# Pair products of the first layer laid out by field and copy, loaded in 128-partition pieces over two queues, with five extra products ahead of the first tile

### What does this kernel compute?

```python
def _cin_forward(x, Ws, bs):          # x: [512, 32, 16]
    x0 = x; h = x; xs = []
    for i in range(3):
        B, F, E = x0.shape
        G = h.shape[1]                # 32, then 64, 64
        z = (x0[:, :, None, :] * h[:, None, :, :]).reshape(B, F * G, E)
        y = relu(einsum('oc,bce->boe', Ws[i], z) + bs[i][None, :, None])   # 128 outputs
        if i != 2: x_keep, h = y[:, :64], y[:, 64:]
        else:      x_keep, h = y, y
        xs.append(x_keep)
    return sum(concatenate(xs, axis=1), axis=2)        # [512, 256]

h = concatenate([_cin_forward(e, ...), dense_ctx], axis=1)    # [512, 272]
h = relu(h @ W_top1 + b_top1)
h = relu(h @ W_top2 + b_top2)
y = h @ W_top3                                                # [512, 1]
```

### What was edited?

In layer 0, partition p now holds field p // 4, and its second factor is row p // 4 + 4 (p mod 4) + s, for s = 0 to 3. The loads of `xs` go by group: 128 partitions with 4 KB each instead of 32 partitions with 8 KB each; `xy` is loaded in two halves, and each group has its own semaphore. The bytes are the same. For tile 0 alone, half of the stores and half of the loads are issued by ScalarE's queue. The remainder of the weights `w_rest` is made with per-partition factors by two VectorE operations over 128 partitions. TensorE makes five full fp32 products of 512 columns into `top` once the stores of tile 0 have landed; nothing reads them. The weights are permuted on the host to fit.

```diff
--- before.py
+++ after.py
@@ -32,7 +32,8 @@
 
 BLOCKS = (0, 1, 0, 1, 1, 0, 1, 0, 0, 1)
 FIELD_OF_ROW = [16 * BLOCKS[r // 16] + r % 16 for r in range(ROWS)]
-SHIFT_ROW = (0, 4, 24, 28)
+COPIES = 4
+WARM_PRODUCTS = 5
 
 Z_SLOTS, ZH_SLOTS, X_SLOTS = 9, 5, 4
 KEEP01_SLOTS, KEEP2_SLOTS = 3, 2
@@ -193,7 +194,7 @@
         w_rest = sb("w_rest", [P, P], F32R)
         keep01 = sb("keep01", [P, KEEP01_SLOTS, N])
         keep2 = sb("keep2", [P, KEEP2_SLOTS, N])
-        bias = sb("bias", [P, 3])
+        bias = sb("bias", [P, 5])
         wt1 = sb("wt1", [P, 2, HID1])
         wt1_dense = sb("wt1_dense", [DENSE, HID1])
         wt2 = sb("wt2", [P, HID1 // P, HID2])
@@ -226,7 +227,7 @@
         s_w_ready = sem("s_w_ready")
         s_xg = [sem(f"s_xg{k}") for k in range(X_SLOTS)]
         s_xx = sem("s_xx")
-        s_xs = [sem(f"s_xs{k}") for k in range(2)]
+        s_xs = [[sem(f"s_xs{k}_{g}") for g in range(L0_GROUPS)] for k in range(2)]
         s_xb = [[sem(f"s_xb{k}_{g}") for g in range(LOADS)] for k in range(2)]
         s_z = sem("s_z")
         s_done = sem("s_done")
@@ -259,35 +260,55 @@
         def zh_of(layer, t, g):
             return zh[:, SPLIT_POS[layer, t, g] % ZH_SLOTS, :, :]
 
+        def rows_to(t, row, *dims):
+            at = xx[t, row:row + 1, :]
+            return bass.AP(at.tensor, at.offset, [list(d) for d in dims] + [[1, P]])
+        def rows_of(t, row, *dims):
+            at = xx[t, row:row + 1, :]
+            return bass.AP(at.tensor, at.offset, [list(d) for d in dims])
+        def both_of(t):
+            return xg[:, t % X_SLOTS, :].unsqueeze(1).broadcast_to([P, 2, P])
+        def store_front(queue, t):
+            queue.dma_start(rows_to(t, 0, (P, P), (32 * N, 2)), both_of(t)).then_inc(s_xx, 16)
+            queue.dma_start(rows_to(t, 64, (P, HALF)), xg[HALF:P, t % X_SLOTS, :]).then_inc(s_xx, 16)
+        def store_back(queue, t):
+            queue.dma_start(rows_to(t, 80, (P, P), (48 * N, 2)), both_of(t)).then_inc(s_xx, 16)
+            queue.dma_start(rows_to(t, 112, (P, HALF)), xg[0:HALF, t % X_SLOTS, :]).then_inc(s_xx, 16)
+        def load_copies(queue, t, which):
+            queue.dma_start(xy[:, t % 2, which, :],
+                            rows_of(t, 16 * which, (N, FIELDS), (0, COPIES), (1, N))).then_inc(s_xs[t % 2][which], 16)
+        def load_others(queue, t, g):
+            queue.dma_start(xs[:, t % 2, GC * g:GC * g + GC, :].rearrange("p c n -> p (c n)"),
+                            rows_of(t, GC * g, (N, FIELDS), (COPIES * N, COPIES), (1, GC * N))
+                            ).then_inc(s_xs[t % 2][g], 16)
         @block.sync
         def _(sp):
             def store_x(t):
-                of = xg[:, t % X_SLOTS, :]
-                both = of.unsqueeze(1).broadcast_to([P, 2, P])
-
-                def to(row, *dims):
-                    at = xx[t, row:row + 1, :]
-                    return bass.AP(at.tensor, at.offset, [list(d) for d in dims] + [[1, P]])
-
                 sp.wait_ge(s_xg[t % X_SLOTS], 16 * GATHERS * (t // X_SLOTS + 1))
-                sp.dma_start(to(0, (P, P), (32 * N, 2)), both).then_inc(s_xx, 16)
-                sp.dma_start(to(64, (P, HALF)), of[HALF:P, :]).then_inc(s_xx, 16)
-                sp.dma_start(to(80, (P, P), (48 * N, 2)), both).then_inc(s_xx, 16)
-                sp.dma_start(to(112, (P, HALF)), of[0:HALF, :]).then_inc(s_xx, 16)
-
-            def rows_of(t, row, *dims):
-                at = xx[t, row:row + 1, :]
-                return bass.AP(at.tensor, at.offset, [list(d) for d in dims])
-
-            def load_shifted(t):
+                store_front(sp, t)
+                if t:
+                    store_back(sp, t)
+            def load_pairs(t):
                 sp.wait_ge(s_xx, 64 * (t + 1))
                 if t >= 2:
                     sp.wait_ge(s_z, POS[0, t - 2, L0_GROUPS - 1] + 1)
                     sp.wait_ge(s_rest_ready, t - 1)
-                sp.dma_start(xy[:, t % 2, :, :], rows_of(t, 0, (N, P), (16 * N, 2), (1, N))).then_inc(s_xs[t % 2], 16)
-                for q, row in enumerate(SHIFT_ROW):
-                    sp.dma_start(xs[32 * q:32 * q + 32, t % 2, :, :].rearrange("p c n -> p (c n)"),
-                                 rows_of(t, row, (N, 32), (1, L0_CHUNKS * N))).then_inc(s_xs[t % 2], 16)
+                load_copies(sp, t, 0)
+                if t:
+                    load_others(sp, t, 0)
+                load_others(sp, t, 1)
+                if t:
+                    load_copies(sp, t, 1)
 
             def load_windows(t, k):
                 if t >= 2:
@@ -310,19 +331,19 @@
                 sp.dma_start(dst, src).then_inc(s_dense_weights, 16)
 
             store_x(0)
-            load_shifted(0)
+            load_pairs(0)
             load_windows(0, 0)
             load_windows(0, 1)
             store_x(1)
             load_windows(0, 2)
-            load_shifted(1)
+            load_pairs(1)
             load_windows(0, 3)
             store_x(2)
             for k in range(LOADS):
                 load_windows(1, k)
             for r in range(TILES):
                 if r + 2 < TILES:
-                    load_shifted(r + 2)
+                    load_pairs(r + 2)
                 if 0 < r and r + 1 < TILES:
                     for k in range(LOADS):
                         load_windows(r + 1, k)
@@ -414,6 +435,11 @@
             act.wait_ge(s_w_rest, 1)
             act.activation(w_rest[:, :], stage_rest[:, 0, :], ACT.Copy).then_inc(s_w_hi, 1)
             act.wait_ge(s_dense_weights, 16 * 7)
+            act.wait_ge(s_xg[0], 16 * GATHERS)
+            store_back(act, 0)
+            act.wait_ge(s_xx, 64)
+            load_others(act, 0, 0)
+            load_copies(act, 0, 1)
             for r, place in PLACES:
                 item = item_at(r, place)
                 if item and is_split(item[0], item[2]):
@@ -440,7 +466,7 @@
                 if z_in_psum(layer, t, g) and COUNT_ZL[layer, t, g] > 1:
                     dve.wait_ge(s_zl_dve, COUNT_ZL[layer, t, g] - 1)
                 if layer == 0:
-                    dve.wait_ge(s_xs[t % 2], 80 * (t // 2 + 1))
+                    dve.wait_ge(s_xs[t % 2][g], 32 * (t // 2 + 1))
                     many = xs[:, t % 2, GC * g:GC * g + GC, :]
                     one = xy[:, t % 2, 0, :]
                 else:
@@ -491,10 +517,11 @@
             dve.wait_ge(s_w_hi, 2)
             dve.tensor_tensor(w_lo[:, :, :, :], stage[:, :, :, :], w_hi[:, :, :, :].bitcast(F32),
                               ALU.subtract).then_inc(s_w_ready, 1)
-            for q in (1, 3):
-                rows = slice(32 * q, 32 * q + 32)
-                dve.tensor_tensor(w_rest[rows, :], stage_rest[rows, 0, :], w_rest[rows, :].bitcast(F32),
-                                  ALU.subtract).then_inc(s_w_ready, 1)
+            dve.tensor_scalar(stage_rest[:, 1, :], w_rest[:, :].bitcast(F32), bias[:, 3:4], None,
+                              ALU.mult).then_inc(s_w_ready, 1)
+            dve.wait_ge(s_w_ready, 3)
+            dve.scalar_tensor_tensor(w_rest[:, :], stage_rest[:, 0, :], bias[:, 4:5], stage_rest[:, 1, :],
+                                     ALU.mult, ALU.add).then_inc(s_w_ready, 1)
             dve.wait_ge(s_w_ready, 4)
             behind = None
             for r, place in PLACES:
@@ -586,6 +613,10 @@
 
             pe.wait_ge(s_w_ready, 4)
             pe.wait_ge(s_dense_weights, 16 * 7)
+            pe.wait_ge(s_xx, 64)
+            for _ in range(WARM_PRODUCTS):
+                pe.matmul(top[:, :], w_whole[:, 0, 0, :], w_whole[:, 0:2, :, :].rearrange("p g c n -> p (g c n)"),
+                          start=True, stop=True)
             for r, place in PLACES:
                 item = item_at(r, place)
                 if item:
@@ -626,15 +657,16 @@
     w0 = a["L0_rec_W0"].reshape(P, FIELDS, FIELDS).transpose(1, 2, 0)
     front = np.zeros((P, L0_CHUNKS, P), np.float32)
     back = np.zeros((P, L0_CHUNKS, P), np.float32)
+    i, q = p // COPIES, p % COPIES
     for s in range(L0_CHUNKS):
-        i, k = f[p], f[np.array(SHIFT_ROW)[p // 32] + p % 32 + s]
+        k = f[i + COPIES * q + s]
         front[:, s] = w0[i, k]
         back[i != k, s] = w0[k, i][i != k]
     rest = np.zeros((P, 2, P), np.float32)
-    for q in range(4):
-        i = np.arange(16)
-        rest[32 * q + i, 0] = w0[i, i + 16]
-        rest[32 * q + i, 1] = w0[i + 16, i]
+    rest[q < 2, 0] = w0[i % 16, i % 16 + 16][q < 2]
+    rest[q < 2, 1] = w0[i % 16 + 16, i % 16][q < 2]
+    take_rounded = np.array([1, -1, 0, 0])[q]
+    take_whole = np.array([0, 1, 0, 0])[q]
 
     def windows(w, swap):
         rows = w.T if not swap else np.concatenate([w.T[:, HALF:], w.T[:, :HALF]], axis=1)
@@ -652,7 +684,8 @@
         "w0_rest": give("w0_rest", rest),
         "w_split": give("w_split", np.stack([w[layer][:, g] for layer, g in SPLITS], axis=1)),
         "w_whole": give("w_whole", np.stack([w[layer][:, g] for layer, g in WHOLES[L0_GROUPS:]], axis=1)),
```

(3 more changed lines are left out.)

### What does the profiler show before the change?

How to read it: one execution, slowest core, us unless ns; L and a number is a source line. 1 busy time by engine, 2 the same in 40 slices (tenths; PEclk the granted TensorE clock), 3 DMA queues, 4 the chain that set the end, 5 groups by cost and what they waited for, 6 DMA issues and landing times.

```text
span 536.7 us, 5134 instructions
## 1 busy us (share of the span) xinstructions
PE 486.4 (91%) x1664; PEld 306.3 (57%) x1664; DVE 438.4 (82%) x409; ACT 259.4 (48%) x319; POOL 401.9 (75%) x241
## 2 busy tenths in 40 slices
PE   0039799999999999999999999999999999999996
PEld 0015356666566667566666667566666666566563
DVE  0348698989999897989898897989898897987970
ACT  1122636464564546445556436555555546555432
POOL 5775449898989797897989697888989573738450
PEclk9998999999999899999999899999999899999999
DMA  7599966676649585757666655857668553440000
GB/s 277 145 334 337 293 201 236 160 272 162 233 145 263 203 244 178 216 229 203 246 159 239 190 185 186 234 200 224 226 153 294 155 179 148 156 158 0 1 1 0
DMA packets 33965, 102.86 MB, mean 192 GB/s; under 512 B 6257, under 2 KB 18801, under 8 KB 23570
## 3 DMA queue, kind: packets, MB, share of 16 engines
q1 hardware_dynamic: 29842, 101.47, 58.4%
q0 software_dynamic: 4096, 1.06, 1.7%
HBM read 97.26 MB, written 5.24 MB: 191 GB/s over the span
## 4 chain that ended last, share of the span: by engine, by line
PE 65%; POOL 3%; DVE 2%; ACT 2%; issue 2%; DVEq 0%; ACTq 0%
PE y L536 29%; PE y L548 10%; PE y L529 10%; PE y L530 10%; POOL zl L347 2%; DVE z L452 2%; PE top L578 1%; PE top L564 1%; PE top L563 1%; ACT zh L370 1%; PE top L571 1%; POOL xg L340 1%; PE y L554 0%; PE top L583 0%; ACT h L393 0%
## 5 line engine op out<-in xcount | busy, mean ns | idle before, releaser
L347 POOL TENSOR_TENSOR zl<-z,zh 128x1024 fp32r<-128x1024 f32 x108 | 259.2, 2403 | 89.6 <-ACT zh L370 88.4
L536 PE MATMUL y<-z,w_whole 128*128 128x512 f32 x512 | 246.4, 610 | 33.1 <-DVE z L452 32.3
L452 DVE TENSOR_TENSOR z<-xb,h 128x1024 f32<-128x1024 f32 x211 | 249.2, 1214 | 6.5 <-ACT h L393 5.0
L370 ACT ACTIVATE zh<-z 128x1024 fp32r<-128x1024 f32 x115 | 121.7, 1058 | 137.3 <-DVE z L452 128.5
L536 PEld LDWEIGHTS y<-z,w_whole 128*128 128x128 f32 x512 | 99.8, 197 | 116.5 <-issue 104.7
L340 POOL DMA_INDIRECT xg<-in_table,idx x128 | 142.1, 1110 | 26.5 <-issue 24.5
L529 PE MATMUL y<-zh,w_hi 128*128 128x512 f32 x320 | 135.7, 424 | 9.1 <-ACT zh L370 6.1
L548 PE MATMUL y<-zl,w_hi 128*128 128x512 f32 x320 | 130.1, 496 | 2.7 <-POOL zl L347 2.7
L530 PE MATMUL y<-zh,w_lo 128*128 128x512 f32 x320 | 127.6, 399 | 0.0
L548 PEld LDWEIGHTS y<-zl,w_hi 128*128 128x128 f32 x320 | 60.5, 190 | 49.0 <-issue 37.3
L466 DVE TENSOR_TENSOR zl<-z_psum,zh 128x1024 fp32r<-128x1024 f32 x45 | 55.1, 1224 | 36.0 <-ACT zh L370 35.8
(11 more groups left out here) (29 smaller groups left out, 116.7 us busy)
## 6 DMA issues: line engine op xcount, KB each, us to landing
xb<-xx SPq DMA_DIRECT2D x64, 1024.0 KB, 5.2
xs<-xx SPq DMA_DIRECT2D x64, 256.0 KB, 6.4
xy<-xx SPq DMA_DIRECT2D x16, 512.0 KB, 4.4
xx<-xg SPq DMA_DIRECT2D x32, 128.0 KB
xg<-in_table,idx POOLq DMA_INDIRECT x128, 5.0
z<-in_w_split SPq DMA_DIRECT2D x1, 1280.0 KB, 7.4
wt<-in_wt SPq DMA_DIRECT2D x2, 512.0 KB
xx<-xg SPq DMA_DIRECT2D x32, 32.0 KB
```

The lines of the kernel that those rows point to most:

```text
L347: pool.tensor_tensor(zl_of(layer, t, g), z_of(layer, t, g), zh_of(layer, t, g).bitcast(F32), ALU.subtract).then_inc(s_zl_pool, 1)
L370: act.activation(zh_of(layer, t, g), z_of(layer, t, g), ACT.Copy).then_inc(s_zh, 1)
L452: dve.tensor_tensor(z_of(layer, t, g), many, one.unsqueeze(1).broadcast_to([P, GC, N]), ALU.mult).then_inc(s_z, 1)
L536: step = pe.matmul(acc, w_whole[:, n, j, :], zs[:, j, :], start=opens and j == 0, stop=ends and j == GC - 1)
```

### What were the times without the change?

| what | before |
|---|---|
| time, median of 3 (lowest to highest) | 538.94 us (537.67 to 539.24) |
| the profiled execution: its own time, and its span | 538.49 us, 536.7 us |
| TensorE busy, whole span | 486.4 us (91%) |
| VectorE, ScalarE, GpSimd busy | 438.4, 259.4, 401.9 us |
| TensorE busy, 160 to 505 us | 344.30 of 345.00 us |
| TensorE busy, 60 to 160 us | 94.37 of 100.00 us |
| TensorE busy, 0 to 31.2 us | 0.00 us |
| VectorE idle before a layer-0 product, until `xs` had landed | 17.6 us, 3 times |
| loads of `xs`: issue to landing, least, median, most | 4.4, 6.4, 15.2 us |

### Faster or slower?

The kernel now needs 1.1% less time.

| what | before | after |
|---|---|---|
| time, median of 6 (lowest to highest) | 538.42 us (534.91 to 540.33) | 531.43 us (526.88 to 532.82) |
| ratio to before, 95% interval | | 0.9885 [0.9844, 0.9926] |
| the profiled execution: time, span | 538.49, 536.7 us | 528.25, 526.4 us |

A forecast was written before the change was run, and what follows sets the result against it. TensorE, busy 344.30 of 345.00 us from 160 us on, was taken to set the pace, so only the start could move. Terms of 4 + 1.5 + 3 = 8.5 us gave 530.4 us, range 526.5 to 535.5.

The forecast's parts named there:

- The first product 4 us earlier: Start, tile 0: faster loads, half the bytes asked for first and two queues bring the first layer-0 product 4 us earlier.
- TensorE already running: 1.5 us more: Layer 0 of tile 0: with TensorE already running, eight matmul records take about 3.6 us instead of 5.13, 1.5 us more.
- 3 us more before tile 2: Before layer 0 of the third tile: shorter `xs` loads remove most of TensorE's idle time from 60 to 65 us, 3 us.
- Nothing after this takes time back: After the first three tiles: TensorE sets the pace, so the time gained at the start is kept.
- The feared other side: First tiles: late gathers and stores swallow the gain, extra products push the first real one, ending at 541 us; slower 0.04.

### Why was the prediction right, and where it was not?

**The main cause.** The kernel became faster because `xs` is loaded at a higher rate in the start, and the rate is higher because each load spans all 128 partitions. Four loads into 32 partitions each moved 222 GB/s with the DMA engines fully busy (24 to 29 us); loads into 128 partitions moved 397 GB/s in the same stretch. The first layer-0 product began at 24.82 us instead of 29.84, and the first sum over kept outputs, at 72.86 us instead of 78.16, kept that lead. It was isolated on the chip: with `xs` in one load of 128 partitions the first sum came at 73.08 us and the kernel took 0.9906 [0.9862, 0.9951] of before; with the same bytes at the same places in two loads of 64 partitions it came at 77.48 us, the rate fell from 400 to 264 GB/s, and the kernel took 1.0025 [0.9981, 1.0070]. The Trainium skill, SBUF — State Buffer, section "Door 1: The DMA port swizzle", says that a DMA's rate goes with how many of 16 ports its partitions reach, that 32 or 64 partitions in a row reach 8 of them (about 218 GB/s) and 128 all 16 (about 436). The traces agree, with 222 and 264 against 397 and 400 GB/s; in the stretch with 264 other loads into 128 partitions run beside.

**"The first product 4 us earlier": right, 5.0 us.** The forecast had three reasons in it: the higher rate, half of the bytes asked for first, and two queues. At the first product the rate and the half both count. With `xs` in a single load, on which both groups wait, the product came at 26.37 us, 3.5 of the 5.0 us, with loads issued 1.0 us sooner than in the changed kernel; from the issue of the loads to the product it took 7.05 us, against 8.83 before and 4.48 after. By the first sum the rate is most of it: that kernel reaches the sum 5.1 of 5.3 us sooner, counted from the issue 3.4 of 4.6. The new loads on one queue without extra products gave a first product at 25.61 us, and the whole gain by the first sum (72.55 us). The second queue and the products with the old loads gave a first product at 29.20 us and no gain that can be measured (0.9970 [0.9927, 1.0014]).

**"TensorE already running: 1.5 us more": the pace was right, the gain was not.** The eight matmul records of layer 0 of tile 0 took 3.86 us, near the forecast 3.6, in place of 5.13. But they stand in two groups with 1.0 us of idle time between them. The second group waits for the second half of `xy`, the last of the four loads issued on the two queues, until 28.47 us, so faster products only wait longer. The five extra products also ran until about 26.87 us, when the first group, ready at 26.12 (24.82 + 1.30), had been waiting 0.75 us. Layer 1 of tile 0 began 4.33 us sooner (33.64 against 37.97 us), not 5.5. With these products left out, tile 0's layer 0 ended 1.1 us later, counted from the issue of its loads, but the first sum over kept outputs came at 71.94 us and not later: what they save is waited away before layer 0 of tile 1, where only the kernel with them waits 0.85 us for `xs`. Nor did the engine keep its pace: behind them its granted clock was at the lower of its two levels, 1.2 GHz instead of 2.4, from 35 to 41 us (0.50 of full), after TensorE had been busy 1.24 of the 5 us from 31 to 36; without the extra products the mean there was 0.72. In the sum this term is nothing.

**"3 us more before tile 2": wrong, 0.** I forecast that most of VectorE's 5.09 us wait for `xs` of tile 2 would go, as the queues get the bytes sooner. The wait stayed, at 4.31 + 0.43 us. One error was to hold still the moment at which VectorE asks: it came 5.3 us sooner too. The load landed 6.1 us sooner in its first half and 4.2 us in its second (61.52 and 63.48 against 67.64 us) and gained no more, because it stands behind four `xb` loads of 1 MB in the same queue. With the loads of tile 2 put behind only the first of the four, the wait for `xs` was gone and the first sum came at 70.55 us. The other error was to count TensorE's idle time from 60 to 65 us as if the `xs` load ended it. It ended at 63.53 us, 4.1 us before `xs` had landed (67.64), with ScalarE's work, and the kernel after has the same pause; even with the wait for `xs` gone 2.53 us of it stayed. TensorE in the kernel before, and in the kernel after:

```profile
63.53 0.47 PE L529 MATMUL y<-zh,w_hi 128*128 128x512 f32 x1 [3.01 <-ACT keep L397]
```

```profile
58.21 0.47 PE L556 MATMUL y<-zh,w_hi 128*128 128x512 f32 x1 [3.03 <-ACT keep L418]
```

**"Nothing after this takes time back": right.** The lead was 5.30 us at the first sum, and 5.31 us at the same sum three tiles later (158.43 against 163.74 us).

**The sum.** 4 + 1.5 + 3 = 8.5 us was forecast, and the medians differ by 7.0; the ratio gives 6.2, with an interval of 4.0 to 8.4 us (0.9885, 0.9926 and 0.9844 of 538.42). The traces show that the change itself gives 5.3: 5.0 at the first product, little after. What lies between 5.3 and 7.0 is not traced to a part of the change, and is less than what the clock does: in the profiled pair it made 5.0 of 10.3 us of difference, by three stretches at 0.96 that only the kernel before had. So the total came out near by luck: the first term was 1 us too small, the two others, 4.5 us together, were not there, and the rest lies within the spread that the clock makes.

**The feared other side** was that gathers and stores of tiles 1 and 2 swallow the gain, and that the extra products push the first real one. The stores of tile 1 were issued at 30.65 us instead of 31.85, and the lead at tile 1 rather grew. The stores of tile 2 did wait for their gathers, until 42.13 us instead of 39.31, but its loads were issued at 47.24 us instead of 50.48 all the same, and no lead was lost. The push was real, 0.75 us, and small.

### What carries over to other kernels?

When a stretch waits for loads, set the moved GB/s beside the busy share of the DMA engines: fully busy at half the rate of other stretches points to the shape of the transfers, and here loads over all 128 partitions moved about 400 GB/s where those over 32 had moved 222 and those over 64, mixed with wide ones, 264. Lay data out so that every load spans all partitions, even if copies of a field then lie in neighbouring ones. A second wait further down the same queue need not get shorter by an earlier start, since the one who waits starts earlier as well (here 5.09 us became 4.74); look at what stands ahead of the load in its queue. And before an engine's idle time is counted as a gain, look at what ended it: it may not be the wait that the change shortens.

### What did the runs show of the hardware that was not expected?

VectorE's multiplications of two operands in SBUF can be held up by a GpSimd operation. The timeline of the kernel without extra products, and its durations of this line (least/median/most ns):

```profile
59.20 2.36 POOL L368 TENSOR_TENSOR zl<-z,zh 128x1024 fp32r<-128x1024 f32 x1
59.28 4.50 DVE L478 TENSOR_TENSOR z<-xs,xy 128x1024 f32<-128x1024 f32 x2 [2.47 <-DMA xs<-xx]
```

```profile
L478 DVE TENSOR_TENSOR z<-xs,xy x32: 1209/1218/3368, 25.1 to 439.9; 128x1024 f32<-128x1024 f32 x32
```

The longest took 3.37 us where the median is 1.22 us. If it is the first of the two at 59.28 us, which together take 4.50, it began 0.08 us behind GpSimd's operation and ended at 62.65, about 1.1 us behind that one's end at 61.56. In the kernel with tile 2 loaded sooner a product of 0.69 us took 2.87, in the same way (GpSimd 59.93 to 62.46 us, VectorE until 63.00), which cost 2.2 of the 4.7 us that the vanished wait had brought. The multiplications of layers 1 and 2, whose second operand `h` lies in PSUM, never took longer than 1.23 us. The Trainium skill, SBUF — State Buffer, section "SBUF: two separate sides", says that an operation of VectorE with two SBUF inputs and one of GpSimd that reads SBUF need the same pair of ports and that the first holds it for its whole length; these durations agree.

Also not expected: of two executions that stand 5.3 us apart at 73 to 78 us, one can gain 5.0 us more behind that by granted clock alone, in three stretches of 40 us at a mean of 0.96 against 1.00, in which TensorE is busy 98 to 100% of the time in both.
